# Earlier rows, portioned blanks, rescheduled weight loads and a reciprocal in PSUM in a two-layer eight-core kernel

## What was changed

Blanks are written in portions of seven behind the sums of an iteration of attention A. The wq and wk of the head and of the join wait for tiles of rows; in the join the memsets and the small table come first, and VectorE waits for the tables at their first use. The loads of the last stage's weights wait for row tiles of J3. Stage W's own weights (W_wo, W_gw, W_tri) are loaded in attention B, and the first expert's slabs are requested one by one as row tiles are done. The experts' rows have three places and are requested a block earlier, ahead of weights. In the recurrence exp(-r) is written over pr, and ln and the reciprocal over pk (both PSUM), with the waits of the matmuls moved to the last readers.

```diff
@@ -331,12 +331,13 @@
                 if blank is not None:
                     y.wait_ge(*z_set(1))
                     parts = blank.rearrange("(a p) d -> a p d", p=128)
-                    for a in range(RROWS // 128):
-                        y.dma_start(out=parts[a], in_=zt[:]).then_inc(z_st.h, 16)
                 for j in range(PAIRS):
                     for it in range(4 * j, 4 * j + 4):
                         y.wait_ge(*o_out(2 * it + 2))
                         y.dma_start(out=sums[it:it + 1, :], in_=un[it % UNS][HD:W1, :]).then_inc(s_st.h, 16)
+                        if blank is not None and it < 28 and it % 4 != 3:
+                            for a in range(7 * (it - it // 4), min(7 * (it - it // 4) + 7, RROWS // 128)):
+                                y.dma_start(out=parts[a], in_=zt[:]).then_inc(z_st.h, 16)
                     y.wait_ge(*s_st(4 * j + 4))
                     y.dma_start(out=rc[:], in_=sums[4 * j:4 * j + 4, :].rearrange("a (b c) -> (a b) c", c=32)
                                 ).then_inc(s_ld.h, 16)
@@ -505,7 +506,9 @@
                 g.dma_start(out=wv[:], in_=W["wvT"]).then_inc(wv_ld.h, 16)
                 g.memset(vaug[:, VN:VN + 64], 0.0).then_inc(one_set.h, 1)
                 g.memset(vaug[:, 0:VN].rearrange("p (a b) -> p a b", b=W1)[:, :, HD:W1], 1.0).then_inc(one_set.h, 1)
+                g.wait_ge(*u_done(2))
                 g.dma_start(out=wq[:], in_=W["wqT"]).then_inc(wq_ld.h, 16)
+                g.wait_ge(*u_done(4))
                 g.dma_start(out=wk[:], in_=W["wkT"]).then_inc(wk_ld.h, 16)
 
             @blk.vector
@@ -639,13 +642,15 @@
             @blk.gpsimd
             def _(g):
                 g.dma_start(out=wv[:], in_=W["wvT"]).then_inc(wv_ld.h, 16)
+                g.memset(vaug[:, VN:VN + 64], 0.0).then_inc(one_set.h, 1)
+                g.memset(vaug[:, 0:VN].rearrange("p (a b) -> p a b", b=W1)[:, :, HD:W1], 1.0).then_inc(one_set.h, 1)
+                g.wait_ge(*x_done(2))
                 g.dma_start(out=wq[:], in_=W["wqT"]).then_inc(wq_ld.h, 16)
+                g.wait_ge(*x_done(4))
                 g.dma_start(out=wk[:], in_=W["wkT"]).then_inc(wk_ld.h, 16)
+                g.dma_start(out=turn[:], in_=W["turn"]).then_inc(tab_ld.h, 16)
                 g.dma_start(out=cosf[:], in_=W["cosF"]).then_inc(tab_ld.h, 16)
                 g.dma_start(out=sinf[:], in_=W["sinF"]).then_inc(tab_ld.h, 16)
-                g.dma_start(out=turn[:], in_=W["turn"]).then_inc(tab_ld.h, 16)
-                g.memset(vaug[:, VN:VN + 64], 0.0).then_inc(one_set.h, 1)
-                g.memset(vaug[:, 0:VN].rearrange("p (a b) -> p a b", b=W1)[:, :, HD:W1], 1.0).then_inc(one_set.h, 1)
                 g.wait_ge(*tab_ld(3))
                 for u in range(NU):
                     c, dst = unit(u)
@@ -734,7 +739,6 @@
             @blk.vector
             def _(v):
                 v.wait_ge(*lw_ld(1))
-                v.wait_ge(*tab_ld(3))
                 for k in range(NTT + 9):
                     i = k - 1
                     if 0 <= i < NTT:
@@ -769,6 +773,7 @@
                     if m >= 0 and m % 2 == 1:
                         u = m // 2
                         c = u // 2
+                        v.wait_ge(*tab_ld(3))
                         v.wait_ge(*rot_done(u + 1))
                         if u >= 2:
                             v.wait_ge(*qk_done(u - 1))
@@ -869,8 +874,9 @@
                 def _(g):
                     g.dma_start(out=wo[:], in_=w_h).then_inc(w_ld.h, 16)
                     g.dma_start(out=gw[:], in_=gate_h).then_inc(gw_ld.h, 16)
-                    for dst, src_h, sig in loads:
-                        g.dma_start(out=dst, in_=src_h).then_inc(sig.h, 16)
+                    for k, (to, src_h, sig) in enumerate(loads):
+                        g.wait_ge(*x_done(2 * k + 1))
+                        g.dma_start(out=to, in_=src_h).then_inc(sig.h, 16)
 
             @blk.sync
             def _(y):
@@ -1086,17 +1087,20 @@
             @blk.gpsimd
             def _(g):
                 last = g.to_reg(RROWS - 1)
-                g.dma_start(out=wo[:], in_=W["woT"]).then_inc(w_ld.h, 16)
-                g.dma_start(out=gw[:], in_=W["gate_wT"]).then_inc(g_ld.h, 16)
-                g.dma_start(out=tri[:], in_=Z["tris"]).then_inc(t_ld.h, 16)
                 if COPIES:
                     g.wait_ge(*Z["cp_done"](64))
-                for c in range(4):
+
+                def slab13(c, k):
+                    g.wait_ge(*r_done(k))
                     g.dma_start(out=ws[:, c * SLABC:c * SLABC + W13C], in_=Z["w13c"][c][0:128, :]
                                 ).then_inc(ws_ld.h, 16)
+
+                def slab2(c, k):
+                    g.wait_ge(*r_done(k))
                     g.dma_start(out=ws[:, c * SLABC + W13C:(c + 1) * SLABC], in_=Z["w2c"][c][0:128, :]
                                 ).then_inc(ws_ld.h, 16)
-                for q in range(NG):
+
+                def scatter(q):
                     g.wait_ge(*six_done(2 * q + 2))
                     for t in range(G):
                         i = q * G + t
@@ -1105,6 +1109,19 @@
                                 out=Z["xs"], out_offset=bass.IndirectOffsetOnAxis(ap=sidx[c][:, i:i + 1], axis=0),
                                 in_=hall[:, i * D:(i + 1) * D], in_offset=None,
                                 bounds_check=last, oob_is_err=False).then_inc(sc_done.h, 16)
+
+                slab13(0, 1)
+                slab13(1, 3)
+                slab2(0, 5)
+                slab13(2, 7)
+                slab2(1, 9)
+                scatter(0)
+                slab13(3, 11)
+                slab2(2, 13)
+                scatter(1)
+                slab2(3, 15)
+                scatter(2)
+                scatter(3)
                 g.wait_ge(*sc_done(2 * NTT))
 
             @blk.sync
...
@@ -1336,7 +1349,7 @@
     nc = K.nc
     NS = NBLK * 4
     with contextlib.ExitStack() as es:
-        xrow = [K.sb(es, f"M_xrow{i}", [128, D], BF16) for i in range(2)]
...
@@ -1379,23 +1392,24 @@
                         in_offset=bass.IndirectOffsetOnAxis(ap=Rt.widx[:, j:j + 1], axis=0),
                         bounds_check=last_w, oob_is_err=False).then_inc(w2_ld[c].h, 16)
 
-                g.wait_ge(*x_z(2))
+                g.wait_ge(*x_z(3))
                 rows(0)
+                rows(1)
                 g.wait_ge(*ws_ld(8))
                 slab13(0, 0)
                 for c in range(1, 4):
                     slab13(0, c)
                     slab2(0, c - 1)
-                rows(1)
                 slab2(0, 3)
                 for j in range(1, NBLK):
                     s = 4 * (j - 1)
+                    if j + 1 < NBLK:
+                        if j >= 2:
+                            g.wait_ge(*xt_mm(j - 1))
+                        rows(j + 1)
                     for c in range(4):
                         g.wait_ge(*m3(s + c + 1))
                         slab13(j, c)
-                        if c == 3 and j + 1 < NBLK:
-                            g.wait_ge(*xt_mm(j))
-                            rows(j + 1)
                         if c > 0:
                             g.wait_ge(*o_mm(s + c))
                             slab2(j, c - 1)
...
@@ -1876,7 +1891,7 @@
     NU = 2 * NDT
     with contextlib.ExitStack() as es:
         ws = [[K.sb(es, f"C_w{n}{i}", [128, NDT * 128], BF16) for n in "kvr"] for i in range(2)]
-        vc, sc, t2, er = [K.sb(es, f"C_{n}", [128, HALF], F32) for n in ("vc", "sc", "t2", "er")]
...
@@ -1931,12 +1946,11 @@
                         t.wait_ge(*w_ld[dt % 2](3 * (dt // 2 + 1)))
                     for i, (src, dst, done) in enumerate(((xk, pk[n % 2], k_mm), (xv, pv, v_mm), (xr, pr, r_mm))):
                         if i == 0 and n >= 2:
-                            t.wait_ge(*ek_done(n - 1))
-                            t.wait_ge(*np_in(n - 1))
+                            t.wait_ge(*y_done(n - 1))
                         if i == 1 and n >= 1:
                             t.wait_ge(*vc_done(n))
                         if i == 2 and n >= 1:
-                            t.wait_ge(*er_done(n))
+                            t.wait_ge(*den2(n))
                         for c in range(2):
                             for di in range(NDT):
                                 o = di * T + h * HALF + c * CH
@@ -1948,11 +1962,11 @@
             def _(s):
                 def tail(n):
                     s.wait_ge(*den2(n + 1))
-                    s.activation(out=den[n % 2][:], in_=den[n % 2][:], func=AF.Ln).then_inc(ln_done.h, 1)
+                    s.activation(out=pk[n % 2][:], in_=den[n % 2][:], func=AF.Ln).then_inc(ln_done.h, 1)
 
                 def tail2(n):
                     s.wait_ge(*ln_done(n + 1))
-                    s.activation(out=den[n % 2][:], in_=den[n % 2][:], func=AF.Exp,
+                    s.activation(out=pk[n % 2][:], in_=pk[n % 2][:], func=AF.Exp,
                                  scale=-1.0).then_inc(rcp_done.h, 1)
 
```

(57 more changed lines are left out.)

## The program it belongs to

```python
# layer 0, attention: 16 heads of 64, causal
out = softmax(mask(q @ k.T / 8)) @ v;  return out @ output_proj.T
# layer 0, ffn: attention with 4 key heads and rotary tables, then 8 experts, top 2
x = x + attn(rope(q), rope(k), v) @ wo.T
h = rmsnorm(x);  topw, topi = top_k(softmax(h @ gate_w.T), 2)
for e in range(8):
    g = silu(h @ w1[e].T) * (h @ w3[e].T)
    out = out + (g @ w2[e].T) * wfull[:, e:e + 1]
# layer 1, attention: a recurrence over time
new_p = maximum(p, u + k_t)
scale_old, scale_cur = exp(p - new_p), exp(u + k_t - new_p)      # both clamped
wkv_t = (scale_old * q + scale_cur * v_t) / (scale_old + scale_cur + 1e-9)
new_p2 = maximum(p + w, k_t);  q2 = exp(p + w - new_p2) * q + exp(k_t - new_p2) * v_t
y = sigmoid(r) * wkv;  return y @ W_o.T
# layer 1, ffn: relu(x @ wi.T + lora of the top expert) @ wo.T
```

## Where the time went without the edit

| | before |
|---|---|
| three runs, us | 3817.99, 3840.43 (median), 3994.83 |
| profiled execution, us | 3799.04; spans of the cores 3738.7 to 3797.4 |
| busy, slowest core | TensorE 2671.8 (70%), VectorE 1333.8 (35%), ScalarE 1317.8 (35%), GpSimd 785.8 (21%) |
| mean granted TensorE clock | 0.858 |
| TensorE in the head, waits for ACT H_h | 48.3 us in 4 |
| TensorE in stage W, waits for ACT W_ht | 99.2 us in 14, longest 29.2 |
| VectorE in stage W, waits for the transfer of W_r | 64.2 us in 3 |
| TensorE in J3, waits for DVE J_x, and for the transfer of J_wo | 57.5 us in 14; 50.0 us in 1 |
| VectorE in J, waits for the transfer of B_turn | 38.4 us in 1 |

### Its profile

How to read it: one execution, slowest core, us unless ns; L and a number is a source line. 1 busy time by engine, 2 the same in 40 slices (tenths; PEclk the granted TensorE clock), 3 DMA queues, 4 the chain that set the end, 5 groups by cost and what they waited for, 6 DMA issues and landing times. The chain is left out here.

```text
span 3797.4 us, 42007 instructions; the slowest of 8 cores (3738.7 to 3797.4 us)
## 1 busy us (share of the span) xinstructions
PE 2671.8 (70%) x13220; PEld 1137.1 (30%) x13472; DVE 1333.8 (35%) x1946; ACT 1317.8 (35%) x1850; POOL 785.8 (21%) x650
## 2 busy tenths in 40 slices
PE   4939974689982449757957977890037735599998
PEld 2313321333321224323423433340013312243343
DVE  3314443645541231111111111117889964210111
ACT  3627762567770211111211111123424434312211
POOL 0000000133310033222312323233147740000000
PEclk9969996899996769878978989895568868799999
DMA  6660015500009624476287355409411146500011
GB/s 151 177 217 24 24 35 150 172 13 24 24 25 177 168 106 91 93 139 146 61 149 153 78 110 94 93 23 302 146 21 21 25 76 184 133 34 23 34 45 39
DMA packets 128787, 361.10 MB, mean 95 GB/s; under 512 B 53246, under 2 KB 53886, under 8 KB 118336
## 3 DMA queue, kind: packets, MB, share of 16 engines
q0 software_dynamic: 63280, 175.18, 24.0%
q1 hardware_dynamic: 65296, 183.21, 14.3%
HBM read 1193.55 MB, written 113.25 MB: 344 GB/s over the span
## 5 line engine op out<-in xcount | busy, mean ns | idle before, releaser
L1436 PE MATMUL M_ps<-B_ws,M_xT 128*128 128x512 bf16 x2443 | 600.2, 399 | 153.2 <-DMA B_ws<-b_w,R_widx 148.8
L1497 DVE TENSOR_TENSOR M_gb<-M_sil,M_ps 128x512 bf16<-128x512 f32 x156 | 107.3, 688 | 840.2 <-PE M_ptg L1447 652.9
L1436 PEld LDWEIGHTS M_ps<-B_ws,M_xT 128*128 128x128 bf16 x2496 | 252.2, 102 | 482.6 <-issue 219.5
L410 ACT ACTIVATE A_E<-A_S 128x1024 bf16<-128x1024 f32 (+1 forms) x320 | 276.5, 896 | 138.4 <-PE A_S L368 136.0
L1471 ACT ACTIVATE M_sil<-M_ps 128x512 f32<-128x512 f32 x156 | 93.1, 597 | 632.1 <-PE M_ps L1436 632.0
L1377 POOL DMA_INDIRECT B_ws<-b_w,R_widx x156 | 155.7, 998 | 732.1 <-PE M_pso L1460 688.7
L410 ACT ACTIVATE B_E<-B_S 128x1024 bf16<-128x1024 f32 (+1 forms) x320 | 275.8, 898 | 73.7 <-PE B_S L368 70.2
L1460 PE MATMUL M_pso<-B_ws,M_gT 128*128 128x512 bf16 x1209 | 297.6, 388 | 2.4 <-issue 0.4
L1751 PE MATMUL D_psi<-D_U,D_wi 128*128 128x512 bf16 x1000 | 243.7, 384 | 16.1 <-ACT D_inter L1779 13.1
L1767 PE MATMUL D_pso<-D_wo,D_inter 128*128 128x512 bf16 x1004 | 220.7, 379 | 1.1
L398 PE MATMUL A_O<-A_E,A_vaug 128*128 128x512 bf16 (+3 forms) x634 | 167.9, 352 | 66.0 <-DVE A_E L437 59.0
(11 more groups left out here) (303 smaller groups left out, 3926.3 us busy)
## 6 DMA issues: line engine op xcount, KB each, us to landing
z_xs<-A_zero SPq DMA_DIRECT2D x128, 256.0 KB, 9.2
xm<-J_x SPq DMA_DIRECT2D x48, 512.0 KB, 4.8
z_ys<-M_yb SPq DMA_DIRECT2D x39, 512.0 KB, 2.8
J_x<-xm SPq DMA_DIRECT2D x32, 512.0 KB, 7.6
H_x<-xin SPq DMA_DIRECT2D x16, 512.0 KB, 4.0
A_rb<-z_rcps SPq DMA_DIRECT2D x32, 256.0 KB
J_x<-xin SPq DMA_DIRECT2D x16, 512.0 KB, 5.6
z_r<-J_ru SPq DMA_DIRECT2D x16, 512.0 KB, 2.7
```

The costliest lines, as they stand in the source:

```text
L410: s.activation(out=E[n % RING][:].rearrange("p (h c) -> p h c", h=2)[:, :, c0:CH], in_=S[n % 2][:].rearrange("p (h c) -> p h c", h=2)[:, : ...
L1436: mm = t.matmul(ps[s % 2][:], xT[j % 2][:, dt * 128:(dt + 1) * 128], ws[:, o:o + CH], start=(dt == 0), stop=(dt == NDT - 1))
L1497: v.tensor_tensor(out=gb[s % 2][:], in0=sil[s % 2][:], in1=ps3[s % 2][:], op=ALU.mult).then_inc(g_done.h, 1)
```

## Forecast, written ahead of the run

Stages follow one another, so waits TensorE loses inside a stage come off the end: 60 + 70 + 30 + 20 + 25 + 10 = 215 us off about 3820 to 3840; predicted 3625 us, between 3565 and 3715.

## Measured

The edit saved 4.1% of the run time.

The changed kernel takes 3666.65 us (median of 4 runs, 3662.87 to 3672.63); the kernel before took 3829.21 us (median of 4). The ratio is 0.9593, with a 95% interval of 0.9541 to 0.9646. In some runs the cores of one or both dies show a lower granted clock and the time is some per cent longer; the ratios leave such runs out, 3994.83 us of the kernel before among them. The profiled execution took 3665.58 us beside 3799.04 before, 133 us less. Its mean granted TensorE clock is 0.869 on the slowest core, 0.858 before.

What follows compares the result with a forecast made beforehand.

Steps and rivals of the forecast that it cites:

- Attention A: TensorE's one 59.0 us wait, behind VectorE's reciprocals queued behind all blanks, goes with portioned blanks; 60 us with the slow restart.
- Join J: VectorE no longer waits for tables before its first tile, so the longest wait, 35.2 us, mostly goes: 30 us.
- Output projection and routing: Stage W: weights there at the start, 45 us; row loads meet fewer slabs, perhaps 25 of VectorE's 64.2 us; 70 together.
- Head and J3: In these two stages row tiles come sooner, gaining 20 us together.
- Experts: Most of 112.4 us for rows stays; work done ahead, some 3 us of M_pso and turning each time, gains 20 to 30.
- Recurrence: With one operand in PSUM, two operations of a unit fall from 3.03 towards 1.28 us; 10 us gained over 16 units.
- The forecast of 15 to 17 us for a loop: Recurrence: r's matmuls after den2, k's after the output; 3 x 3.6 us matmuls, 5.30 each when slow, plus about 3.5 us.

## Looking back

### Why the time lay in the range and two terms had the wrong sign

The measured 3666.65 us lies in the range of 3565 to 3715 us, 42 us above the forecast of 3625. The sum was 215 us; the stages gave a mean of 122 us over the cores of the profiled runs, 133 us on the slowest. That the time came so much nearer than the sum is in part luck: the sum was taken off 3820 to 3840 us, while the kernel before took 3799 us in its profiled execution and 3791 to 3822 us beside the experiments. Term by term:

- **Attention A, forecast 60 us, measured 59.8.** This is the main cause of the gain. Before, VectorE waited once for 61.9 us for a transfer of the softmax's sums, queued behind all 128 blanks on SyncE's queue, and TensorE for 59.0 us behind VectorE. With the blanks put back ahead of the sums and all else as changed, the stage went from 354.6 to 413.6 us and the kernel's profiled run took 3726.39 us.
- **Join J, forecast 30 us, measured 31.0.** VectorE no longer waits 38.4 us for tables before its first tile. This rests on the traces; it was not tried alone.
- **Output projection and routing, forecast 70 us, measured 44.4** (23.3 up to its first matmul, 21.1 behind it). The mechanism was right and the size off, as far as the traces show; this was not tried alone. Of the 45.3 us for W_tri, 19.9 us were the start of the stage and stand there still, and VectorE's waits for the rows W_r fell by 15.7 us on core 0 (64.2 to 48.5) where 25 were forecast.
- **Head and J3, forecast 20 us, measured 7.8.** The waits for row tiles in J3 were not loads' doing: 57.5 us before, 55.9 us after.
- **Experts, forecast 25 us gained, measured 21.4 us lost.** This is the step that failed. It said that the turning of the next block's rows and M_pso, a step's product with its w2 slab, done ahead of the wait for the slab, would be saved. A change of expert is set by the transfers of its slabs: from the arrival of its first w13 slab to that of its fourth 44.7 us passed before and 44.3 us after (means of 56 changes), so work done earlier only makes the wait longer. Two things then cost time. One is the slow clock. Before, eight short transposes and the M_pso ran at the granted clock of 0.50 (1.2 GHz) that follows the long wait, and 16 long matmuls filled most of the 11 us until the next block's first slab. After, the 16 matmuls follow the long wait at once and take 5.7 us in the mean instead of 3.8, which alone would cost nothing, as the next slab has not landed when they end: with the short work gone from there, TensorE waits again, 3.9 us instead of 1.0. But behind this second wait the clock is at 0.50 once more and 16 further matmuls take 5.2 us instead of 3.7. The other is the row request, which delayed the first slab of each change by 1.3 us: with rows requested behind that slab the stage took 1153.7 us instead of 1164.4. With one wait added to that kernel, so that the short work comes behind the slab's arrival again, it took 1144.0 us, less on every core and near the 1143.0 of before. With that wait alone and the rows still requested first, six cores gained 11.8 us back and two lost 20 to 28 us. With the rows put back behind the last w13 slab the stage took 1140.8 us, and the kernel 3647.07 us.
- **Recurrence, forecast 10 us gained, measured 2.5 us lost.** That two operations fall from 3.03 and 3.10 to 1.2 us was right. Wrong was that other VectorE work stays as it was: what stood beside GpSimd's products moved. C_sc went from 0.79 to 2.33 us and lies in the loop; the scan of C_nst went from 2.34 to 3.89 us and does not. With GpSimd's product C_t cut to 64 columns the scan was back at 2.35 us and the unit stayed at 17.1 us. The loop in the trace is output 1.21, k matmuls behind a wait 6.10, exp 1.02, scan 2.35, differences 1.28, C_sc 2.33, then 0.69 and 1.28: 16.3 us, and some 0.7 us between them. No run freed C_sc, so its share is read from the trace. The forecast of 15 to 17 us for a loop fits the length of 17.0 us and not its make-up: it was three groups of matmuls and 3.5 us, which is 14.3 us at 3.6 us a group and 19.4 at 5.30, where the trace has one group of matmuls and 9.1 us of VectorE; r's matmuls follow v's there without a wait for the denominator.

The Trainium skill's page "SBUF — State Buffer", section "Who interferes with whom", says that VectorE's second pair of ports is GpSimd's, held by a lock for a whole instruction, and that an operation with two SBUF inputs meets it. The trace agrees: C_nst's scan started 0.62 us into a 2.35 us product and took 3.89 us; the 1.73 us left of the product and the scan's own 2.34 make 4.07. C_sc, which reads one SBUF tile, shows the same in the trace: it started 0.57 us into a product of 2.34 us and took 2.33 us, where the 1.77 us left and its own 0.79 make 2.56.

The forecast's sign and range stood because its large terms were read from single long waits with one releaser each, and two of them came out within 1 us; the misses, 93 us in sum, were all too kind to the change.

### What to carry to other kernels

Where a transfer sets the end of a stretch, moving work ahead of the wait saves nothing; look at what comes to stand behind the wait, and whether enough is left there to last until the next transfer, since each further wait here brought another stretch at the slow clock. A request that may be early should still not be issued in front of the one that the stretch waits for. Freeing a VectorE operation of its collision with GpSimd's work only helps if that work does not then meet another one in the loop. Bulk writes on a queue that also carries a short chain of dependent transfers belong in portions between them.

### What the runs showed of the hardware

The cores 0 and 1, 2 and 3, 4 and 5, 6 and 7 disturb one another, as far as the traces can show it. In the changed kernel a change of expert, from the arrival of its first w13 slab to that of its fourth, takes 40.2 to 41.4 us while the neighbour has no change, and 43.1 to 52.5 us where the two overlap for over 20 us (a change counted for this from TensorE's first wait to the next block's first slab, and each core's time from its own first instruction). A straight line fitted to the 448 changes of the eight traces has 41.3 us without overlap, 0.24 us more for each us in which the neighbour too is between its first and fourth slab, and at most 0.013 us more for any other core. In the run with the added wait the changes of cores 4 and 5 overlapped for 300 us in sum instead of 130, and their stage took 20 to 28 us longer. No run moved this overlap on purpose, so it is a reading of the traces. The Trainium skill's "HBM Reference", section "Specifications (TRN2)", has the two cores of a pair share a memory domain's bandwidth; the traces agree as far as they go.
